# The second block's projections issued between the first block's units, in an mLSTM layer with two MLPs

## The chip, the cores and the metric

One NeuronCore of a Trainium2 chip runs the whole program. The metric is the device time of one execution in microseconds (us); the time of a kernel is the median of its runs. Engines: TensorE (PE in the rows; PEld is its weight load), VectorE (DVE), ScalarE (ACT), GpSimd (POOL) and SyncE (SP). All DMAs are issued by SyncE or ScalarE.

## The reference, cut to what matters

`x` is 4 x 1024 x 512, fp32.

```python
xn = layernorm(x)
h_in = rmsnorm(xn) * norm1
q, k, v, o_pre = h_in @ wq, h_in @ wk, h_in @ wv, h_in @ w_og      # 256, 256, 512, 512 columns, 8 heads
i, f = cap(h_in @ w_ig + b_ig), cap(h_in @ w_fg + b_fg)            # cap(z) = 15 * tanh(z / 15)
F = cumsum(log_sigmoid(f)); Dm = causal(F[s] - F[t] + i[t]); m = max_t(Dm)
C = (q @ k.T / sqrt(32)) * exp(Dm - m); h = (C / max(|sum C|, exp(-m))) @ v
x1 = xn + (sigmoid(o_pre) * rmsnorm_per_head(h)) @ w_out
mlp = (silu(h2 @ w_gate) * (h2 @ w_up)) @ w_down                   # h2 = rmsnorm(x1), 2048 hidden
ghost = the same form on xn, 1376 hidden, its three weights = lut[index], 16 values
out = x + x1 + mlp + ghost
```

## The kernel before

**Blocks.** The 4096 tokens are cut into eight blocks of 512 (four sequences, two halves each), and a block into four row groups of 128. Every fp32 matrix product is done as three products of rounded parts (high x high, high x low, low x high; `split`, L716 to L722), so a projection of one row group is twelve matmuls of 512 columns into one PSUM bank. The low part of an operand is made on VectorE or GpSimd by subtracting ScalarE's rounded copy.

**Stages of a block.** `front(at)` has the gate logits (L921, L922), twelve projections `proj(at, n)` (n = 0 to 3 queries and keys, 4 to 7 values, 8 to 11 output gates), the transposes of q and k (`q_k_T`, L767) and the gate rows: VectorE's running sum and running maximum over 512 tokens, the row factors and ScalarE's exponentials of them. Then come eight *units* (four row groups, two groups of four heads): `unit_1` (exponents L785, scores L794), `unit_2` (values: the read of the state kv L802 and the products L805) and `unit_3` (state update L813). VectorE masks, weights, adds and updates between them (L1652 to L1684) and GpSimd makes MX (L1967) and the weighted values (L1982). After two units a row group is normed (`norm_1`, `norm_2`), gated and transposed (`ho_T`); then the output projection (`out_proj`), the residual `x1_`, the row norm `h2_` and its transposes follow, and in the end the layer norm and transposes of the next block's rows (`ln_stats`, `ln_apply`, `x_T`).

**What is interleaved.** From the second block on, a block's units stand between the sixteen MLP tiles (gate, up and down products) of the block before: `tiles(at)`. The MLP of block n runs in `tiles` of block n + 1. The first block has no such tiles: its front, its units (`units_first` on every engine) and then the whole `front(SECOND)` stand one after the other, and the first block's last head transposes, output projection and h2 transposes are written into `front(SECOND)`. `FIRST`, `SECOND` and `TAIL` are the first two blocks and the pass that does the last block's MLP without any units. The ghost MLP of all eight blocks runs behind the tail. The index lookups of its weights (`look_up`, on ScalarE and VectorE) are spread over blocks 3 to 8 and the tail after a fixed plan.

**Order.** Each engine executes its own list in order; waits are on semaphores counted by `Steps`. So what an engine issues late in the list waits for all before it. The order of TensorE in the first units is written out by hand:

```python
for u in range(UNITS):
    if u + 1 < UNITS:
        unit_1(FIRST, u + 1)
    unit_2(FIRST, u)
    unit_3(FIRST, u)
```

**Buffers and queues.** The rows of the second block are loaded by ScalarE's queue in unit 0 (L1306) into `raw_gu`, normed by VectorE in units 1 to 3 and transposed in units 4 and 5. The value and output-gate weights (`vo_w`) share their place with the lookup's buffers `look_w` and the raw MLP weights `raw_mlp`; so SyncE reloads them from DRAM before each later block (`reload_vo(1)` values, `reload_vo(2)` output gates, L511). `reload_vo(2)` is issued in tile 15 of a block, behind the wait for the last look-up's store (L629 to L632). SyncE's loads of the MLP tiles are `load_gu` (L534) and `load_dn` (L540). The first MLP tiles' raw weights (`load_mlp`) are split into high and low parts once, by ScalarE (L1092) and GpSimd (L1943), and stored.

Of the kernel before, what the change touches and what calls it, by code (L numbers as in the profile page):

```python
# [150 lines left out]
def program(nc, x, w_attn, w_gates, norm1, b_gates, mh_w, norm2, w_mlp, lut, idx, out):  # L151
# [3 lines left out]
    with ctx:  # L155
# [17 lines left out]
        with nc.sbuf_tensor("raw_mlp", [P, 4, 3 * D], f32) as raw_mlp:  # L173
            pass
# [3 lines left out]

        raw_gu = sb("raw_gu", [P, 2, GU])
        raw_dn = sb("raw_dn", [P, D])  # L180
        with nc.sbuf_tensor("first_rows", [P, 8, D], f32) as first_rows:
            pass
# [5 lines left out]
        hm = sb("hm", [P, TOK])  # L188
        HH = [sb(f"hidden_{s}", [P, TOK], f32r) for s in ("hi", "lo")]
# [53 lines left out]
        def rows(half):  # L243
            o = XN[1 - half]
            return o[0:H, 3, :], o[0:H, 2, :], o[0:H, 1, :], o[:, 0, :]
        gts = ar[0:4 * H, :, :].rearrange("p a b -> p (a b)")
        ah = hn[0:H, :, :].rearrange("p a b -> p (a b)").bitcast(f32r)
        rwe = ex[:, :, :].rearrange("p a b -> p (a b)")
        qn = vw[:, :, :, :].rearrange("p a b c -> p (a b c)")[:, 0:2 * H * DQ].rearrange("p (a n) -> p a n", a=2)
# [3 lines left out]
        x_raw = raw_gu[:, :, :].rearrange("p a (b n) -> p (a b) n", b=2)  # L253
# [5 lines left out]
        h2_rows0 = [hr[:, :, :].rearrange("p a b -> p (a b)")[:, 0:D], raw_dn[:], th[:], hm[:]]  # L259
# [16 lines left out]
        ld_mlp = [sem(f"ld_mlp{i}") for i in range(5)]  # L276
# [31 lines left out]
        pool_pad = sem("pool_pad")  # L308

# [124 lines left out]
        def pair_stored(e, at, n):  # L434

            e.wait_ge(st_w, count(at, 16 * PER_PAIR, 16 * (n + 1)))

        def raw_slot(m):
            return m % 4 if m >= 2 else 4

        def raw_part(m):
            raw = raw_mlp[:, m % 4, :] if m >= 2 else raw_gu[:, :, :].rearrange("p a n -> p (a n)")[:, 0:3 * D]
            return raw.rearrange("p (g n) -> p g n", g=3)

        def raw_loads(m):
            return 16 * (m + 1 if m < 2 else (m - 2) // 4 + 1)
# [8 lines left out]
        def ho_bank(at, i):  # L455
            return A if not here(at, FIRST) else GB if i < NB - 1 else ACC[3]
# [32 lines left out]
        def _(sp):  # L489
            sp.sem_inc(ld_x[0], 16)  # L490
            for z in range(2):
# [22 lines left out]
            def load_mlp(m):  # L514
                dst = raw_part(m).rearrange("p g n -> p (g n)")
                sp.dma_start(dst, w_mlp[m]).then_inc(ld_mlp[raw_slot(m)], 16)
# [73 lines left out]

            def tiles(at):
# [4 lines left out]
                for t in range(NM):  # L596
                    if here(at, SECOND):
# [3 lines left out]
                        if 2 <= t and t + 3 < NM:  # L601
# [3 lines left out]
                    elif here(at, TAIL):  # L605
                        sp.wait_ge(st_w, (BATCH - 1) * 16 * PER_PAIR)
# [5 lines left out]
                    if t == 0 and not here(at, SECOND):  # L612
# [32 lines left out]
                if here(at, SECOND):  # L645
                    store_dn(NM - 1)
                    reload_vo(1)
                    reload_vo(2)
# [10 lines left out]
            sp.wait_ge(st_w, 16 * ((BATCH - 1) * PER_PAIR + LEFT))  # L659
# [3 lines left out]
            for z in range(2):  # L663
                sp.wait_ge(ld_vo[z], 32 + 32 * HALVES * (BATCH - 1))
# [47 lines left out]
        def _(pe):  # L712
# [20 lines left out]
            def proj(at, n):  # L733
# [16 lines left out]
                split(AB[n % 2][:], [pair(XH[at[1]], S_, k, toks(i)) for k in range(KT)],  # L750
# [1363 lines left out]
```

## Time and profile before

| what | value |
|---|---|
| median of 3 runs (lowest, highest) | 2504.74 us (2503.79, 2504.97) |
| the profiled execution's own time | 2502.98 us |
| its span (first to last instruction) | 2501.1 us, mean granted TensorE clock 0.989 |
| busy: PE, PEld, DVE, ACT, POOL | 97%, 78%, 50%, 37%, 24% |
| PE by 40 slices of the span, tenths | 7 in the first, 9 or more (as 9) in all others |
| chain that ended last | PE 86%, DVE 8%, issue 2%, ACT 2% |
| reloads `vo_w_hi`, `vo_w_lo` (1 MB each), issue to landing | 6.4 and 9.4 us |

The busy time of an engine is an average over stages; the rows further down are taken stage by stage. A matmul's record is about 0.39 us long while the next starts 0.23 us after it, since they are pipelined: TensorE's cost is read from start to start. The granted clock is the share of 2.4 GHz that the throttle passed; 0.50 is the level of 1.2 GHz.

### The profile page before, as it was taken

What the parts mean: (1) busy time and instruction counts of PE and PEld (TensorE: products, weight loads), DVE (VectorE), ACT (ScalarE), POOL (GpSimd) and SP (SyncE); (2) the same over time, 40 slices, a digit from 0 to 9 for tenths busy, and PEclk for the clock granted to TensorE, in tenths of its full rate; (3) what the DMA queues carried; (4) which work ended last, traced back from release to release, by engine and by line L of the source; (5) the groups of instructions that cost most, each with busy time, mean ns of one, the idle gap of its engine ahead of it and who ended that gap; (6) DMA issues with size and microseconds to landing.
All of it is one profiled execution on the core that took longest, in us unless ns stands there. A gap on an engine that the chain in (4) does not pass through costs nothing.

```text
span 2501.1 us, 33077 instructions
## 1 busy us (share of the span) xinstructions
PE 2425.6 (97%) x11376; PEld 1953.9 (78%) x11376; DVE 1255.8 (50%) x2209; ACT 915.5 (37%) x1683; POOL 611.8 (24%) x498
## 2 busy tenths in 40 slices
PE   7699999999999999999999999999999999999999
PEld 5477787787777777777777777878888888888887
DVE  5766635774675566467466657744222222222222
ACT  5243235445444444545353554554111111111111
POOL 2326442321322222122123213222111111111111
PEclk9699999999999999999999999999999999999999
DMA  4126572564456256445534734676768767867865
GB/s 157 59 70 234 205 295 98 177 217 168 154 195 241 106 176 230 162 155 194 216 135 164 272 129 150 213 290 223 262 242 288 269 239 272 284 236 261 288 220 200
DMA packets 115657, 509.39 MB, mean 204 GB/s; under 512 B 11136, under 2 KB 11136, under 8 KB 80160
## 3 DMA queue, kind: packets, MB, share of 16 engines
q1 hardware_dynamic: 109344, 495.94, 55.7%
q10 hardware_dynamic: 6144, 11.27, 1.4%
q8 instruction: 97, 1.59, 0.2%
q14 instruction: 72, 0.59, 0.1%
HBM read 419.48 MB, written 87.69 MB: 203 GB/s over the span
## 4 chain that ended last, share of the span: by engine, by line
PE 86%; DVE 8%; issue 2%; ACT 2%; DMA 1%; POOL 1%; DVEq 0%; SPq 0%; ACTq 0%; POOLq 0%
PE gate_bank L721 21%; PE up_bank L721 21%; PE acc L909 14%; PE bank_a L721 7%; PE acc L912 7%; PE bank_b L721 7%; PE bank_b L794 2%; PE bank_a L805 2%; DVE look_w L1486 1%; PE bank_b L802 1%; PE bank_a L756 1%; PE gate_bank L756 1%; ACT look_w L1135 1%; DVE hn L1712 1%; DVE st L1392 1%
## 5 line engine op out<-in xcount | busy, mean ns | idle before, releaser
L721 PE MATMUL up_bank<-act_hi,gud 128*128 128x512 f32 x1728 | 591.8, 403 | 0.0
L721 PE MATMUL gate_bank<-act_hi,gud 128*128 128x512 f32 x1728 | 576.2, 394 | 6.8 <-DMA gud<-mlp_parts 4.8
L1958 POOL TENSOR_TENSOR hidden_lo<-hm,hidden_hi 128x512 fp32r<-128x512 f32 x216 | 282.1, 1306 | 1145.4 <-ACT hidden_hi L1061 1145.4
L909 PE MATMUL acc<-gud,hidden_hi 128*128 128x512 f32 x1728 | 437.1, 395 | 0.9 <-ACT hidden_hi L1061 0.9
L1491 DVE SCALAR_TENSOR_TENSOR th<-th,gate_bank 128x512 f32<-128x512 f32 x216 | 147.9, 685 | 521.5 <-ACT th L1056 521.5
L1061 ACT ACTIVATE hidden_hi<-hm 128x512 fp32r<-128x512 f32 x216 | 135.9, 629 | 695.6 <-PE acc L912 684.7
L721 PEld LDWEIGHTS up_bank<-act_hi,gud 128*128 128x128 f32 x1728 | 324.6, 188 | 81.0 <-issue 13.5
L721 PEld LDWEIGHTS gate_bank<-act_hi,gud 128*128 128x128 f32 x1728 | 325.3, 188 | 79.7 <-DMA gud<-mlp_parts 5.2
L909 PEld LDWEIGHTS acc<-gud,hidden_hi 128*128 128x128 f32 x1728 | 320.0, 189 | 67.8 <-issue 3.5
L721 PE MATMUL up_bank<-act_lo,gud 128*128 128x512 f32 x864 | 337.7, 391 | 0.0
L721 PE MATMUL gate_bank<-act_lo,gud 128*128 128x512 f32 x864 | 337.6, 391 | 0.0
L1056 ACT ACTIVATE th<-gate_bank 128x512 f32<-128x512 f32 x216 | 128.7, 596 | 407.7 <-PE gate_bank L721 407.7
L1497 DVE SCALAR_TENSOR_TENSOR hm<-th,up_bank 128x512 f32<-128x512 f32 x216 | 148.5, 687 | 244.5 <-PE up_bank L721 240.2
L912 PE MATMUL acc<-gud,hidden_lo 128*128 128x512 f32 x864 | 231.5, 390 | 0.0
L1135 ACT ACTIVATE look_w<-look_w,lt,ld 128x512 f32<-128x512 int32 x280 | 216.1, 804 | 0.0
L721 PEld LDWEIGHTS up_bank<-act_lo,gud 128*128 128x128 f32 x864 | 162.3, 188 | 45.0 <-issue 13.4
L912 PEld LDWEIGHTS acc<-gud,hidden_lo 128*128 128x128 f32 x864 | 162.7, 188 | 34.2
L721 PEld LDWEIGHTS gate_bank<-act_lo,gud 128*128 128x128 f32 x864 | 162.8, 188 | 31.9
L1486 DVE COPY_PREDICATED look_w<-look_w 128x512 f32<-128x512 int32 x228 | 178.2, 825 | 10.6 <-ACT look_w L1125 4.5
L1910 POOL TENSOR_TENSOR rh<-sm,half_pow 128x8 f32<-128x8 f32 x32 | 62.1, 1940 | 189.1 <-DVE sm L1708 189.1
L1967 POOL TENSOR_TENSOR MX<-mhl,hm 40x1024 fp32r<-40x1024 f32 x32 | 64.0, 2001 | 173.7 <-DVE mhl L1601 168.2
L1949 POOL TENSOR_TENSOR look_w<-look_w 128x512 fp32r<-128x512 f32 x35 | 47.7, 1364 | 136.9 <-ACT look_w L1149 136.9
(286 smaller groups left out, 2979.2 us busy)
## 6 DMA issues: line engine op xcount, KB each, us to landing
gud<-mlp_parts SPq DMA_DIRECT2D x112, 1024.0 KB, 5.0
gud<-ghost_parts SPq DMA_DIRECT2D x88, 1024.0 KB, 5.3
gud<-mlp_parts SPq DMA_DIRECT2D x112, 512.0 KB, 3.7
gud<-ghost_parts SPq DMA_DIRECT2D x88, 512.0 KB, 4.2
ghost_parts<-look_w SPq DMA_DIRECT2D x35, 512.0 KB, 3.4
mlp_parts<-gud SPq DMA_DIRECT2D x16, 1024.0 KB, 3.9
vo_w_hi<-vo_parts SPq DMA_DIRECT2D x14, 1024.0 KB, 6.4
vo_w_lo<-vo_parts SPq DMA_DIRECT2D x14, 1024.0 KB, 9.4
```

The source lines that it names most:

```text
L721: mm = pe.matmul(dst, l[a], r[c], start=first and k == 0 and n == 0, stop=last and k == len(lhs) - 1 and n == 2)
L909: pe.matmul(ACC[i][:], HH[0][:, toks(i)], W3[:, z, 2, n, :], start=t == 0 and n == 0, stop=False)
L912: mm = pe.matmul(ACC[i][:], HH[1][:, toks(i)], W3[:, z, 2, 0, :], start=False, stop=t == last)
L1056: act.activation(th[:], GB[:], ACT.Tanh, scale=0.5).then_inc(of.tanh.sem, 1)
L1061: act.activation(HH[0][:], hm[:], ACT.Copy).then_inc(of.hid.sem, 1)
L1135: ins = act.activation(level_of(n, what), bit0(), ACT.Identity, bias=lt[:, 2 * what:2 * what + 1], scale=ld[:, what:what + 1])
L1486: dve.copy_predicated(level_of(n, lower), mask_of(n, k).bitcast(i32), level_of(n, upper)).then_inc(look_vec, 1)
L1491: dve.scalar_tensor_tensor(th[:], th[:], 1.0, GB[:], ALU.add, ALU.mult).then_inc(of.gated.sem, 1)
L1497: dve.scalar_tensor_tensor(hm[:], th[:], 0.5, UB[:], ALU.mult, ALU.mult).then_inc(of.hm.sem, 1)
L1910: pool.tensor_tensor(dst, src, half_pow[:, 0:n], ALU.pow).then_inc(stage.sem, 1)
L1958: pool.tensor_tensor(HH[1][:], hm[:], HH[0][:].bitcast(f32), ALU.subtract).then_inc(of.low.sem, 1)
L1967: pool.tensor_tensor(MX[0:n, :, :], mhl[0:n, j * P:(j + 1) * P].unsqueeze(1).to_broadcast([n, H, P]), hm32[0:n, 0:H].unsqueeze(2).to_broad ...
```

## The change

- TensorE: `front(SECOND)` is taken apart. Behind `unit_2` of the first block's unit u and ahead of its `unit_3` stand now the gates (u = 0), the projections 0 to 5 (u = 1 to 6), the logits' transposes (u = 2) and the q and k transposes (u = 3 to 6). Projections 6 to 11, the gate rows, the last head transposes, the output projection, the h2 transposes and the factors follow the units, in a new order.
- The second block's rows are loaded at the start (ScalarE's queue, behind the first block's), normed in `front(FIRST)` and transposed there.
- ScalarE, VectorE and GpSimd get the matching pieces of the second front inside and behind `units_first`. So that both blocks' data fit, the second block's values, q, k, gate rows and projections 0 to 7 get buffers and banks of their own.
- The raw MLP weights are kept in four slots inside the value and gate weights' place (slot order 0, 2, 1, 3). Tiles 0 and 1 are loaded behind the second block's value projections and split before and behind its gates; tiles 2 and 3 are loaded behind its gate projections.
- `reload_vo(2)` moves from tile 15 of a block to tile 0 of the next one, behind the store of the MLP rows; the tail has none, and what waited for it there waits for one less.

The diff, cut to its core:

```diff
@@ sync
-            wait(sp, vec_ln, FIRST, 0, f"xn{NB - 1}")
-            load_mlp(0)
             wait(sp, vec_xT, FIRST, NB - 1, "lo")
             store_xt(1, XH[1])
+            sp.wait_ge(st_vo, 64)
+            wait(sp, pe_v, SECOND, NB - 1)
+            for m in (0, 1):
+                load_mlp(m)
             wait(sp, vec_x1, FIRST, NB - 1, "x1")
             sp.dma_start(rows_of(x1_rows, 0), XN[0][:]).then_inc(st_x1, 16)
-            sp.wait_ge(mlp_lo[1], 1)
-            load_mlp(1)
-            sp.wait_ge(st_vo, 64)
             wait(sp, pe_o, SECOND, NB - 1)
-            for m in (2, 3, 4):
+            for m in (2, 3):
                 load_mlp(m)
...
                         sp.dma_start(rows_of(mlp_rows, first), XN[1 - half][:]).then_inc(st_mlp[1 - half], 16)
                         if not here(at, TAIL):
+                            pair_stored(sp, at, span_of(kind)[0] - 1)
+                            sp.sem_inc(sp_passed, 1)
+                            reload_vo(2)
                             wait(sp, vec_xT, mb, NB - 1, "lo")
...
-                        if t == NM - 1 and kind < 2:
-                            pair_stored(sp, at, stored - 1)
-                            sp.sem_inc(sp_passed, 1)
-                            reload_vo(2)
@@ tensor
+                    if n == 6 and here(at, FIRST):
+                        x_T(FIRST, 0, xn_first)
+                        x_T(FIRST, 1, xn_first)
+                factors(at)
+                if here(at, FIRST):
+                    x_T(FIRST, 2, xn_first)
+                    x_T(FIRST, 3, xn_first)
...
                 unit_2(FIRST, u)
+                if u == 0:
+                    gates(SECOND)
+                elif u < 7:
+                    proj(SECOND, u - 1)
+                if u == 2:
+                    natural(SECOND)
+                if 3 <= u < 7:
+                    q_k_T(SECOND, u - 3)
                 unit_3(FIRST, u)
                 if u in (3, 5, 7):
                     ho_T(FIRST, u // 2 - 1)
-                if u in (4, 5):
-                    for i in (0, 1):
-                        x_T(FIRST, 2 * (u - 4) + i, xn_first)
-
-            front(SECOND)
+            proj(SECOND, 6)
+            proj(SECOND, 7)
+            gate_rows(SECOND)
+            ho_T(FIRST, NB - 1)
+            proj(SECOND, 8)
+            for i in range(NB):
+                out_proj(FIRST, i)
+            proj(SECOND, 9)
+            for i in range(NB):
+                h2_T(FIRST, i)
+            factors(SECOND)
+            proj(SECOND, 10)
+            proj(SECOND, 11)
             tiles(SECOND)
@@ scalar
+            act.dma_start(xn_first, x[TOK:2 * TOK, :].rearrange("(i p) n -> p i n", p=P)).then_inc(ld_x[1], 16)
             gates_hi()
...
                 ho_T(FIRST, 2)
+                v(at, 2)
+                v(at, 3)
+                gate_rows(at)
+                ho_T(FIRST, NB - 1)
+                a_high(at)
+                o(at, 0)
+                act.wait_ge(vec_copy, NB)
+                for part in (0, 1):
+                    mlp_hi_(0, part)
+                exps(at)
+                o(at, 1)
...
+                o(at, 2)
+                o(at, 3)
+                wait(act, vec_rows, at, 0, "carry")
+                for part in (0, 1):
+                    mlp_hi_(1, part)
@@ vector
                 for i in range(NB):
                     dve.tensor_copy(XN[1][:, i, :], xn_first[:, i, :]).then_inc(vec_copy, 1)
+                ho_T(at, NB - 1)
+                gate_maxima(SECOND)
+                x1_(at, 0)
+                gate_factors(SECOND)
+                for i in range(1, NB):
+                    x1_(at, i)
+                for i in range(NB):
+                    h2_(at, i)
...
+                row_factors(SECOND)
+                for i in range(NB):
+                    open_gate(SECOND, i)
@@ gpsimd
                 norm_root(at, NB - 1)
+                for part in (0, 1):
+                    mlp_lo_(0, part)
                 for i in range(NB):
                     x1_root(at, i)
+                mx_(SECOND, 0)
+                for part in (0, 1):
+                    mlp_lo_(1, part)
```

## Rows read from the trace of the kernel before

**Rows 1.** Stretch: length, busy PE, PEld, DVE, ACT, POOL, clock, DMA share, GB/s.

```profile
59.00:125.00 66.00, 39.72 (x195) 25.79 (x196) 46.47 (x102) 20.51 (x51) 21.80 (x18) 0.71 0.15 55
```

**Rows 2.** TensorE in order: start us, us, line, tile, count, idle before and releaser.

```profile
66.38 0.71 PE L802 MATMUL bank_b<-kv,qkT 128*128 128x260 f32 x2
...
68.45 0.32 PE L813 MATMUL bank_b<-vw,kn 128*32 128x65 f32 x8 [0.52 <-DVE tt L1669]
...
71.03 0.70 PE L802 MATMUL acc<-kv,qkT 128*128 128x260 f32 x2 [0.54 <-DVE first_rows L1660]
...
96.04 0.71 PE L802 MATMUL bank_b<-kv,qkT 128*128 128x260 f32 x2 [2.44 <-DVE ct L1660]
...
103.08 0.80 PE L785 MATMUL bank_a<-MX,AL 128*128 128x512 f32 x1 [1.47 <-POOL MX L1967]
...
105.38 1.11 PE L802 MATMUL acc<-kv,qkT 128*128 128x260 f32 x2
...
120.68 1.23 PE L802 MATMUL acc<-kv,qkT 128*128 128x260 f32 x2 [3.38 <-DVE first_rows L1660]
...
182.35 0.79 PE L721 MATMUL up_bank<-act_hi,gud 128*128 128x512 f32 x1
```

**Rows 3.** ScalarE in order, start of the kernel: the first weights' copies.

```profile
11.12 1.33 ACT L1081 ACTIVATE qk_w_hi<-raw_gu,n 128x512 fp32r<-128x512 f32 x2 [0.70 <-DMA raw_gu<-w_attn]
```

**Rows 4.** Stretch during the first loads.

```profile
8.00:10.00 2.00, 0.00 (x0) 0.00 (x0) 1.21 (x8) 1.99 (x7) 0.66 (x1) 1.00 0.97 393
```

**Rows 5.** VectorE in order, the first block's running sum.

```profile
36.02 1.27 DVE L1586 TENSOR_TENSOR_SCAN xn<-one,gcar,xn 8x512 f32<-8x512 f32 x1 [7.05 <-ACT xn L1248]
```

**Rows 6.** TensorE in order, one row group's four transposes.

```profile
161.59 0.60 PE L756 MATMUL acc<-ident,hr 128*128 128x128 f32 x4
```

**Rows 7.** Stretch that holds one value projection of the first block.

```profile
41.12:43.84 2.72, 2.72 (x14) 2.25 (x12) 2.66 (x3) 0.69 (x1) 2.12 (x1) 1.00 0.00 0
```

**Rows 8.** VectorE in order: two key rows' steps, and the copies behind the units.

```profile
42.38 2.27 DVE L1608 TENSOR_TENSOR xn<-xn,mx 8x512 f32<-8x512 f32 x1
44.69 0.68 DVE L1610 TENSOR_TENSOR xn<-xn,mx 8x512 f32<-8x512 f32 x1
...
131.39 1.43 DVE L1762 COPY xn<-first_rows 128x512 f32<-128x512 f32 x4
```

**Rows 9.** Stretches: one residual step; all maxima and factors (see DVE's busy time).

```profile
140.88:143.08 2.20, 2.20 (x11) 1.81 (x10) 1.94 (x5) 0.00 (x0) 0.00 (x0) 1.00 0.00 0
154.90:162.89 7.99, 7.99 (x45) 6.74 (x44) 7.68 (x10) 4.19 (x9) 2.37 (x2) 1.00 0.30 100
```

**Rows 10.** GpSimd in order, the first MX.

```profile
41.72 2.39 POOL L1967 TENSOR_TENSOR MX<-mhl,hm 40x1024 fp32r<-40x1024 f32 x1 [26.84 <-DVE mhl L1601]
```

**Rows 11.** ScalarE in order, before the second block's first tile.

```profile
174.28 1.57 ACT L1092 ACTIVATE gud<-raw_gu 128x1024 fp32r<-128x1024 f32 x2
...
179.14 0.69 ACT L1212 ACTIVATE hm<-bank_a,r 128x512 f32<-128x512 f32 x1 [2.03 <-PE bank_a L721]
```

**Rows 12.** SyncE's DMA issues: one in a middle block, two at the tail.

```profile
574.78 0.40 SPq L616 DMA_DIRECT2D mlp_rows<-xn  x1
...
1631.88 0.34 SPq L554 DMA_DIRECT2D ghost_parts<-look_w  x1
...
1639.69 0.32 SPq L534 DMA_DIRECT2D gud<-mlp_parts  x1
```

**Rows 13.** TensorE in order: a middle block's ninth projection, the tail's first tiles.

```profile
596.50 0.39 PE L721 MATMUL bank_b<-vo_w_hi,act_hi 128*128 128x512 f32 x1
...
1649.26 0.80 PE L721 MATMUL gate_bank<-act_hi,gud 128*128 128x512 f32 x1 [4.78 <-DMA gud<-mlp_parts]
...
1656.78 1.98 PE L909 MATMUL acc<-gud,hidden_hi 128*128 128x512 f32 x8
```

**Rows 14.** ScalarE in order, the tail's first hidden copy.

```profile
1650.34 0.61 ACT L1061 ACTIVATE hidden_hi<-hm 128x512 fp32r<-128x512 f32 x1
```

**Rows 15.** Stretch at the start of the second block's front.

```profile
126.00:128.00 2.00, 2.00 (x6) 0.74 (x5) 1.92 (x3) 0.16 (x1) 0.00 (x0) 0.58 0.00 0
```

More of the change, by code:

```diff
@@ L749, in proj @@
                     wait(pe, act_o, at, n - 2 - 2 * NB)
-                split(AB[n % 2][:], [pair(XH[at[1]], S_, k, toks(i)) for k in range(KT)],
+                split(pj_bank(at, n)[:], [pair(XH[at[1]], S_, k, toks(i)) for k in range(KT)],
                       [(w_part(0, kind)[:, k, :], w_part(1, kind)[:, k, :]) for k in range(KT)])\
@@ L919, in front @@
                 tiles_left(pe, MLP.hm, at)
+                if here(at, SECOND):
+                    wait(pe, vec_rows, FIRST, 0, "factors")
                 for k in range(KT):
@@ L948, in front, with factors @@
                 mm.then_inc(pe_gates.sem, 1)
-                q_k_T(at, 2)
-                proj(at, 4)
-                q_k_T(at, 3)
-                for n in range(5, 9):
-                    proj(at, n)
-                    if n == 6 and here(at, SECOND):
-                        for i in range(NB):
-                            h2_T(FIRST, i)
+            def factors(at):
                 wait(pe, act_gates, at, 0, "exps")
@@ L967, in front @@
                 mm.then_inc(pe_gates.sem, 1)
+            def front(at):
+                gates(at)
+                if not here(at, FIRST):
+                    pe.wait_ge(mlp_lo[1], NM)
+                    down(MLP, previous(previous(at)), NM - 1, NM - 1)
+                proj(at, 0)
+                natural(at)
+                proj(at, 1)
+                q_k_T(at, 0)
+                proj(at, 2)
+                q_k_T(at, 1)
+                proj(at, 3)
+                gate_rows(at)
+                q_k_T(at, 2)
+                proj(at, 4)
+                q_k_T(at, 3)
+                for n in range(5, 9):
+                    proj(at, n)
+                    if n == 6 and here(at, FIRST):
[5 more added lines that the diff above has]
+                    x_T(FIRST, 3, xn_first)
                 for n in range(9, 12):
@@ new lines, in qk @@
+            def qk(at, i):
+                R1 = r1[at[1]]
+                bank = pj_bank(at, i)
+                wait(act, pe_qk, at, i)
+                if i >= 2:
+                    wait(act, pe_qkT, at, i - 2)
+                elif not here(at, SECOND):
+                    act.wait_ge(pe_unit.sem, pe_unit.before(at))
+                act.activation(qn(at, i), bank[:, 0:H * DQ], ACT.Copy, scale=R1[:, 1, i:i + 1]).then_inc(act_qk.sem, 1)
+                act.activation(kn_(at)[:, i, :], bank[:, H * DQ:], ACT.Copy, scale=R1[:, 0, i:i + 1]).then_inc(act_qk.sem, 1)
@@ new lines, in qkT_, with v @@
+            def qkT_(at, i):
+                wait(act, pe_qkT, at, i)
+                for z in range(2):
+                    act.activation(qkT_of(at)[:, z, :, i * P:(i + 1) * P],
+                                   GB[:, z * G * P:(z + 1) * G * P].rearrange("p (g n) -> p g n", g=G),
+                                   ACT.Copy).then_inc(act_qkT.sem, 1)
+            def v(at, i):
+                wait(act, pe_v, at, i)
+                if i == 0 and here(at, SECOND):
+                    act.wait_ge(pool_ones, 1)
+                act.activation(va_(at)[:, i * H * VS:(i + 1) * H * VS].rearrange("p (h d) -> p h d", h=H)[:, :, 0:DV],
+                               pj_bank(at, NB + i)[:].rearrange("p (h d) -> p h d", h=H), ACT.Copy,
+                               scale=r1[at[1]][:, 0, i:i + 1]).then_inc(act_v.sem, 1)
@@ new lines, in o, with front @@
+            def o(at, i):
+                wait(act, pe_o, at, i)
+                if i < 2:
+                    tiles_left(act, MLP.low, at)
+                else:
+                    wait(act, vec_o, at, i - 2)
+                act.activation(to[i % 2][:], AB[i % 2][:], ACT.Tanh, scale=r1[at[1]][:, 2, i:i + 1]).then_inc(act_o.sem, 1)
+            def front(at):
+                if looks(at) and at[1] == 0:
+                    load_idx(at, 0)
+                logits(at)
+                qk(at, 0)
+                if here(at, FIRST):
+                    weights_hi(2)
+                qk(at, 1)
+                qkT_(at, 0)
+                gate_logs(at)
+                qk(at, 2)
+                qkT_(at, 1)
+                qk(at, 3)
+                gate_rows(at)
+                qkT_(at, 2)
+                v(at, 0)
+                qkT_(at, 3)
+                a_high(at)
+                v(at, 1)
+                v(at, 2)
+                exps(at)
+                if here(at, FIRST):
+                    x_T(FIRST, 0)
+                    x_T(FIRST, 1)
+                v(at, 3)
+                if here(at, FIRST):
+                    x_T(FIRST, 2)
+                    x_T(FIRST, 3)
@@ L1263, in front @@
                 for i in range(NB):
-                    o(i)
-                    if i == 1:
-                        split(1)
-                if first:
+                    o(at, i)
+                if here(at, FIRST):
                     weights_hi(3)
@@ L2012, in tiles @@
                 done = 0
-                if here(at, SECOND):
-                    for m in (0, 1):
-                        for part in (0, 1):
-                            mlp_lo_(m, part)
-                if stage:
+                if stage and not here(at, SECOND):
                     mx_(at, 0)
```

407 lines of the change are left out of this document (184 added, 223 removed).

## The prediction

> **What bounds the kernel now.** I read the page first: TensorE is busy 97% of the span, and its row by slices is full everywhere except at the front. So a change can win only where TensorE waits. Second, the stretches [rows 1]: from 59 to 125 us, the units of the first block, TensorE is busy 39.7 of 66 us at a mean granted clock of 0.71, so for (1 - 0.71) / 0.5 = 58% of that time at the 1.2 GHz level. Third, TensorE in order of time through the units [rows 2]: the values of units 0 and 1 begin at 66.38 and 71.03, a cycle of 4.65 us with 0.52 us of waiting for VectorE in it; units 4 and 5 are 9.34 us apart (96.04 to 105.38), because the exponents wait for GpSimd's MX. The values of unit 7 begin at 120.68, and the second block's first up product, which I take as the end of the stage, at 182.35: 61.67 us later, in which nearly all of the second block's front and the first block's output projection run one after the other. Fourth, I looked for holes later on: one of 4.78 us stands at 1649, at the entry of the tail, where TensorE waits for a weight load.
>
> **The change, step by step.** All sums are made against the profiled execution, 2502.98 us (span 2501.1 and 1.9 around it); the median of the runs, 2504.74, lies 1.76 above it.
>
> **1. The first block's front gets longer.** The second block's 1 MB of rows is now loaded behind the first block's, ahead of the projection weights. Before, ScalarE already idles 0.70 us for the second half of those weights [rows 3], and the transposes follow on that engine, so a delay passes on whole. The engines move 393 GB/s there [rows 4], so 1 MB is 2.7 us: the cost lies between 0, if SyncE's weights are served first, and 2.7. I take 2.3, near the upper end, because the row of 393 GB/s shows no room and the request is issued first. The Trainium skill (DMA: Bandwidth & Descriptors, section on queues, rings and completion order) says that a DMA engine takes turns between the queues that have work, a packet from one and then one from the next. By that rule the weights' last packets come out nearly the whole 2.7 us late; no row of before has these two queues loaded together for long. The layer norm of those rows (statistics, square, apply) moves into VectorE's front; it costs nothing, because VectorE waits 7.05 us there for ScalarE's gate row [rows 5]; were that cover gone, its 5 to 6 us would delay the maxima. The sixteen transposes of the rows move too, four in 0.44 us of TensorE [rows 6] (next group 0.43 later), and here TensorE has no idle time: 1.8 us. Their low parts on VectorE and ScalarE copies lie in idle time. Front: 4.1 us later.
>
> **2. The units.** A projection, twelve matmuls, takes 2.72 us at full clock [rows 7]. Put between a unit's values and its state, it delays that state, the state's update and the masked exponents that VectorE does in order behind it. The 0.52 us wait [rows 2] is covered, so a plain cycle becomes 4.65 - 0.52 + 2.72 = 6.85 us; with eight gate matmuls instead (0.23 each, 1.8) 5.95; with 0.44 of q and k transposes 7.3; with the transposes of a finished pair besides 7.7. The two cycles that wait for MX stay at 9.34: the chain there runs through the norm on VectorE, the root and MX on GpSimd, and the projection fits under it (1.5 of values, 2.72 and 0.44 are 4.7, before the 7.0 at which 103.08 comes). Sum over seven cycles: 5.95 + 6.85 + 9.34 + 7.7 + 9.34 + 7.7 + 7.3 = 54.2, before 54.3 (120.68 - 66.38). So the units take as long as they did, with six projections, the gates and four groups of q and k transposes inside. The removed layer norm on VectorE is what pays for it. ScalarE's added copies (under 5 us a cycle, its logarithm's table loads among them) run a cycle ahead of their readers. GpSimd's fill of ones for the second block's values stands ahead of its first weighting, beside the gates: nothing. The two raw MLP loads move on SyncE behind the fourth value projection, as their buffers lie in its weights; 1.6 MB at the 393 GB/s of [rows 4] are 4 us, and ScalarE comes to split them some 7 us later: nothing, and each us over that would delay the factors. The clock is the unknown: at 1.2 GHz a projection would take 5.4.
>
> **3. From the last values to the first up product.** TensorE has left: two projections, the gate rows and head transposes, one projection, four output products, one projection (with the unit's own end 26.5 us), and then it waits for VectorE, which is late next. VectorE's chain, from 120.68 as zero: norm, gating and the four copies ended at 132.82, 12.1 us [rows 8], of which some 1.2 is the slow clock: 10.9. Then the head's low part 0.68, maxima and factors 7.99 and four residual steps of 2.20 [rows 9]: 28.4. GpSimd's split of the first MLP tile now runs beside this. A key row took 2.27 us beside GpSimd's MX, and its like 0.68 [rows 8, 10]; I add one such loss, 1.6; bounds 0 and three (three instructions), 4.8. The Trainium skill (SBUF — State Buffer, who interferes with whom) says that a VectorE instruction with two SBUF inputs and a GpSimd one that reads SBUF exclude each other for a whole instruction. By that rule the three would cost up to 4.8 and the sum would gain 3.2 less; the row shows one such case. Then four h2 rows, eight scale and low steps, the factors' copy and the first gate at no more than 0.68 each: 14 x 0.68 = 9.5, so 39.5. Now ScalarE: two tanh of 0.69, the second tile's split of 1.57 that used to stand ahead of them, and 2.5 us from the last tanh's end to the up product as before (179.83 to 182.35) [rows 2, 11]. Together 39.5 + 1.4 + 1.6 + 2.5 = 45.0, against 61.67: 16.7 us gained. TensorE's own path (two more projections, the factors and the gate product behind 32.7) is shorter by some 2.
>
> **4. The tail.** Before, SyncE issues the store at 1631.88, waits for it, issues the output gate's reload and only then tile 1's load at 1639.69 [rows 12]. The reload moves into the next block's first tile, which the tail has not, and with it goes the wait, so that load is issued near 1632.3 and the hole of 4.78 us closes. The next limit is ScalarE: its hidden copy at 1650.34, behind the look-ups that hang on VectorE, does not move, ends at 1650.95, and the down product starts there instead of at 1656.78 [rows 13, 14]: 5.8 us gained, 4.78 of hole and the rest slow clock behind it.
>
> **5. The six other blocks.** There the reload goes behind the store of the MLP rows, at 574.78 in one of them, past that store and ahead of the activation store on SyncE. It is needed by the ninth projection at 596.50 [rows 12, 13], 21.7 us later. Two reloads take under 10 on the page: no cost. If it came later than that, the excess would count six times.
>
> Sum: -4.1 + 0.1 + 16.7 + 5.8 = 18.5 us; 2502.98 - 18.5 = 2484.5, and 1.76 more for the median: 2486.2, written 2486.
>
> **The rivals.** **A, the clock (slower).** Place: the units. If the 1.2 GHz level that the rows show for 58% of that stretch held throughout, every plain cycle would gain 2.7 of projection and 1.3 of values, and the two others 2.5: 5 x 4.0 + 2 x 2.5 = 25 us, so 18.5 - 25 = -6.5 and 2511. It is slower from the point where three quarters of the cycles are slow. For it: the row of 0.71. Against it: the wait gaps shrink, since each cycle now holds over 4 us of dense matmuls, and the second front's dense start brings the clock up at 126 to 128 us (0.58, then full) [rows 15]. Half of it, 12 us, gives 2498.5. **B, the tail's load is not what holds it.** If the load comes late for another reason, 5.8 us are missing: 2492. Against it: nothing but the reload stands between 1631.88 and 1639.69. **C, VectorE's chain is longer.** The end of the stage hangs on one engine's order, 39.5 us long; if GpSimd stops it three times and the norm keeps its 12.1, it is 4.4 longer: 2490.5. For it: 14 steps one behind the other. **D, the change does not do what it says:** the projections only move TensorE's idle time, as VectorE's chain would end the stage at the same time anyway. Then only the tail is gained and the front is lost: 2504.74 - 5.8 + 4.1 = 2503. Against it: that chain could not start before 124 for want of logits, and 20 us of TensorE work stood in it. **E, better:** the load hides and no port is lost: 2482.
>
> **How the numbers follow.** Chances: the forecast with C and E around it 0.76 (its own range 2480 to 2492), B 0.08, half of A 0.09, A 0.03, D 0.04. The time is the forecast's, 2486. The range goes from 2478 (E, with 3 to 4 us of the h2 and scale steps, which I bounded from above, and some 1 us of cycle) to 2497, which takes in B and C together (2496.5), and leaves out A, most of its half, D and about as much as that again of what I can't see: some 0.18. A change of 0.2%, 5 us, is about what a measurement of this kernel can tell from none, so faster means under 2499.7: forecast, B and half of A, 0.93. Within 0.2%: D, 0.04. Slower: A, 0.03.
>
> **What would show it.** In the profile after: a first projection some 2 us later (step 1); seven unit cycles of 6 to 9 us at a granted clock near 1 (step 2); VectorE without gaps from the last unit to the gates, TensorE waiting for h2 rows (step 3); no hole at the tail's second tile (step 4); no wait of projections on reloads (step 5). Wrong: a clock near 0.5 through the units, ScalarE late with q or k copies, or a first projection that did not move.

## The result and the profile after

The changed kernel takes 2496.5 us, the median of 9 runs (2492.55 to 2499.0), beside 2504.96 us for the kernel before in 9 runs on the same chip (2502.78 to 2508.15). The ratio is 0.9965, with a 95% interval of 0.9956 to 0.9974: 8.5 us gained, not the 18.5 that were forecast. The profiled execution took 2494.94 us (span 2492.8, mean granted clock 0.992), 8.3 us of span under that of before.

First TensorE in order of time: the first transposes, the first block's units (the rows that answer to [rows 2]), the end of the stage and the tail (to [rows 13]). Columns: start, us, line, tile, count, idle before and what ended it.

```profile
14.34 1.09 PE L775 MATMUL bank_b<-ident,xn 128*128 128x128 f32 x4 [14.34 <-DVE xn L1484]
...
72.02 1.11 PE L819 MATMUL bank_b<-kv,first_rows 128*128 128x260 f32 x2
...
78.42 0.71 PE L819 MATMUL acc<-kv,first_rows 128*128 128x260 f32 x2 [0.68 <-DVE first_rows L1732]
...
85.10 0.71 PE L819 MATMUL bank_b<-kv,first_rows 128*128 128x260 f32 x2 [0.47 <-DVE ct L1732]
...
92.15 0.50 PE L802 MATMUL bank_a<-MX,AL 128*128 128x512 f32 x1 [2.07 <-POOL MX L2051]
...
94.66 1.24 PE L819 MATMUL acc<-kv,first_rows 128*128 128x260 f32 x2 [1.15 <-DVE first_rows L1732]
...
98.25 0.63 PE L740 MATMUL acc<-qk_w_hi,act_lo 128*128 128x512 f32 x1
98.68 0.63 PE L740 MATMUL acc<-qk_w_hi,act_hi 128*128 128x512 f32 x1
...
104.64 0.71 PE L819 MATMUL bank_b<-kv,first_rows 128*128 128x260 f32 x2 [0.52 <-DVE ct L1732]
...
111.69 0.50 PE L802 MATMUL bank_a<-MX,AL 128*128 128x512 f32 x1 [1.99 <-POOL MX L2051]
...
129.76 0.70 PE L819 MATMUL acc<-kv,first_rows 128*128 128x260 f32 x2 [2.07 <-DVE first_rows L1732]
...
161.85 1.12 PE L775 MATMUL acc<-ident,ar 128*128 128x128 f32 x4 [3.57 <-DVE ar L1591]
...
176.18 0.79 PE L740 MATMUL up_bank<-act_hi,gud 128*128 128x512 f32 x1
...
1642.29 0.47 PE L740 MATMUL gate_bank<-act_hi,gud 128*128 128x512 f32 x1 [0.63 <-DVE th L1562]
...
1647.94 2.08 PE L931 MATMUL acc<-gud,hidden_hi 128*128 128x512 f32 x8
```

The reader is to see the projection at 98: its products start 0.43 us apart, where 0.23 is the full clock. It stands behind two waits, 2.07 us for GpSimd's MX and 1.15 for VectorE. Units are counted from 0 here, as in the prediction: the values of units 3 and 4 are 9.98 us apart (94.66 to 104.64). (Some of the expectations below call the values at 94.66 and 113.77 those of units 4 and 6; it is the exponents ahead of these values that belong to units 4 and 6.) From the first values to unit 7's it is 57.74 us (72.02 to 129.76), to the up product another 46.42 (176.18).

The stretch of [rows 1] now, with the same columns: length, busy PE, PEld, DVE, ACT, POOL, clock, DMA share, GB/s.

```profile
59.00:125.00 66.00, 54.19 (x261) 37.46 (x260) 36.13 (x75) 28.54 (x71) 18.12 (x15) 0.87 0.06 26
```

TensorE is busy 54.2 of 66 us, before 39.7; the clock rose from 0.71 to 0.87, not to 1.

The start of the kernel, ScalarE in order, where [rows 3] stood:

```profile
10.80 1.28 ACT L1120 ACT_TABLE_LOAD   x1 [10.80 <-DMA raw_dn<-w_gates]
12.10 0.90 ACT L1120 ACTIVATE gates_w<-raw_dn,n 128x16 fp32r<-128x16 f32 x4
12.90 2.55 ACT L1131 ACTIVATE qk_w_hi<-raw_gu,n 128x512 fp32r<-128x512 f32 x4
```

The loads of the first 30 us in the changed kernel: queue, count, KB, us from issue to landing.

```profile
first_rows<-x ACTq DMA_DIRECT2D x1, 1024.0 KB, 8.6
...
raw_dn<-w_gates SPq DMA_DIRECT2D x1, 32.0 KB, 7.0
```

And the same small load in the kernel before:

```profile
raw_dn<-w_gates SPq DMA_DIRECT2D x1, 32.0 KB, 3.4
```

ScalarE no longer idles between the weight copies (four in a row at 12.90); it stands still ahead of them, for the 32 KB of gate weights. VectorE's layer norm waits for ScalarE's copy of these, and the first transposes, at 14.34, for that norm. In the kernel before they start at 10.53.

The stretch behind the units, VectorE in order:

```profile
143.06 0.69 DVE L1793 TENSOR_TENSOR act_lo<-gate_bank,act_hi 128x512 fp32r<-128x512 f32 x1 [2.43 <-ACT act_hi L1338]
...
148.60 1.72 DVE L1654 SCALAR_TENSOR_TENSOR mhl<-mx,mhl 8x512 f32<-8x512 f32 x1
...
162.50 2.12 DVE L1591 TENSOR_SCALAR first_rows<-xn,rs 128x512 f32<-128x512 f32 x1
```

The second and third are long where GpSimd is at work beside them (its split of the first MLP tile, 4.24 us from 148.49, and MX, 2.17 us from 162.17); the like of the second takes 0.68 alone, and that of the third 0.44.

The tail on SyncE's queue, beside [rows 12]:

```profile
1629.05 0.34 SPq L576 DMA_DIRECT2D ghost_parts<-look_w  x1
1629.61 0.32 SPq L556 DMA_DIRECT2D gud<-mlp_parts  x1
```

The load follows the store by 0.56 us instead of 7.8. TensorE's hole of 4.78 us is gone (0.63 at 1642.29), and the down product starts at 1647.94 instead of 1656.78.

### The profile page after: what moved, and what is told of

It reads as the page before. It is cut to its first block and busy times, and to the rows that moved or that the text cites. A ratio compares the mean times of both kernels' runs of the same rounds, so it can differ in the third digit from the quotient of the medians.

```text
span 2492.8 us, 33084 instructions
## 1 busy us (share of the span) xinstructions
PE 2425.2 (97%) x11376; PEld 1952.6 (78%) x11376; DVE 1256.1 (50%) x2209; ACT 914.8 (37%) x1683; POOL 611.2 (25%) x499
```

## The experiments

All but two start from the changed kernel. A ratio is to the kernel before. Intervals are some 3 us to either side, so what one edit is worth is read from its profile; the ratio says whether the whole agrees.

**1. The rows' load later.**

```diff
-            act.dma_start(xn_first, x[TOK:2 * TOK, :]...)
             gates_hi()
             weights_hi(0)
+            act.dma_start(xn_first, x[TOK:2 * TOK, :]...)
```

> The changed kernel with one edit: ScalarE issues the load of the second block's rows behind the copies of the first projection's weights (12.4 us) instead of behind the first block's rows. Theory (the 1 MB load delays the 32 KB load of the gate weights, 3.4 to 7.0 us from issue to landing, and ScalarE's table load, VectorE's layer norm and the transposes all stand behind it): the gate weights land in about 3.4 us again, the first transposes start near 10.5 instead of 14.34 us, the units' start and everything behind it come 3.8 us sooner, and the time falls by 3 to 4 us from the changed kernel's 2496.5, to about 2493. Rival (the first projection's own weights are what waits, as my prediction said): they land later by what the rows' load takes, so ScalarE waits ahead of its weight copies whichever comes first, and the first transposes stay at 13 us or later. Second rival (the new layout or the extra layer norm delays the front): no change at 14.3.

Measured: 2492.08 us, ratio 0.9947 (0.9934 to 0.9961). The gate weights land in 4.5 us, and ScalarE and TensorE start sooner:

```profile
8.18 1.28 ACT L1120 ACT_TABLE_LOAD   x1 [8.18 <-DMA raw_dn<-w_gates]
```

```profile
11.71 1.08 PE L775 MATMUL bank_b<-ident,xn 128*128 128x128 f32 x4 [11.71 <-DVE xn L1484]
```

2.6 of the 3.8 us come back. This execution was the slowest of the five (2495.99 us), and of its gain only 0.5 us is left at the first up product (175.68 us for 176.18), since the units and the stretch behind them took longer in it; so the 4.4 us between the medians are not shown by this profile. In the two combined versions below, with the same edit, the transposes start at 10.87 and 11.76; in five other profiles without it between 13.66 and 14.80. So the load of 1 MB is what delays the start, through the small load behind it. Both rivals fall. The rest of the longer front, 41.12 us from gates to first exponents before and 42.70 after, I put down to the moved transposes (1.6 us); other profiles of either kind have a microsecond more (42.36 before, 43.57 in this one), for a reason not looked into.

**2. MX ahead of the norm's root.**

```diff
-                    if u in (1, 3, 5):
-                        mx_(at, u // 2 + 1)
+                    if u == 1:
+                        mx_(at, 1)
+                    if u in (2, 4):
+                        mx_(at, u // 2 + 1)
                     if u in (2, 4, 6):
                         norm_root(at, u // 2 - 1)
```

> The changed kernel with one edit: GpSimd makes MX of row groups 2 and 3 ahead of the norm's root instead of behind it, as soon as the exponents that read the MX before are out. Theory (the two waits of 2.07 and 1.99 us for MX, and the 1.2 GHz stretch that follows each, are what step 2 missed): no wait for MX in units 4 and 6, no products at 0.43 us apart in the projections behind them, no 1.9 us state update on VectorE beside MX; the two cycles of 9.56 and 9.98 us and the one of 8.86 fall to 7 to 8.2, and the units end 5 to 8 us sooner; time about 2490. Rival (the clock falls through the units whatever the waits are, since TensorE is less than full there): the waits go, but projections still run at 0.43 us apart; 2 to 3 us gained, 2494. Second rival (VectorE's norm, which now gets its root 2 us later, is the next bound): less than 1 us gained.

Measured: 2491.79 us, ratio 0.9949 (0.9936 to 0.9963). TensorE through unit 3:

```profile
94.11 0.71 PE L819 MATMUL acc<-kv,first_rows 128*128 128x260 f32 x2 [1.65 <-DVE first_rows L1732]
94.66 1.00 PE L822 MATMUL acc<-va,first_rows 128*128 128x65 f32 x8
95.47 0.48 PE L740 MATMUL acc<-qk_w_hi,act_hi 128*128 128x512 f32 x1
95.78 0.39 PE L740 MATMUL acc<-qk_w_lo,act_hi 128*128 128x512 f32 x1
96.01 0.40 PE L740 MATMUL acc<-qk_w_hi,act_lo 128*128 128x512 f32 x1
...
101.37 0.70 PE L819 MATMUL bank_b<-kv,first_rows 128*128 128x260 f32 x2 [0.52 <-DVE ct L1732]
```

The MX waits are gone, the projection runs at 0.23 us, and the cycle behind unit 3's values takes 7.26 us instead of 9.98. All seven take 51.29 us instead of 57.74 (56.17 in the second profile of the changed kernel, run 9). VectorE's update of the state, 1.91 us beside MX in the changed kernel (at 90.47), takes 0.59. As the theory said; but this edit takes away wait and slow clock together.

**3. TensorE kept at work through the wait.** Eight products are added whose result is overwritten.

```diff
+                if u in (3, 5):
+                    wait(pe, vec_unit, FIRST, u - 1, "heads")
+                    filler(A, 8)
                 if u + 1 < UNITS:
                     unit_1(FIRST, u + 1)
```

> The changed kernel with the waits for MX left as they are, but eight products of 512 columns, whose result is overwritten, put into TensorE's list ahead of the exponents of units 4 and 6, so that TensorE runs through the wait. It tells the clock from the wait. Theory (the slow stretch follows from TensorE's standing idle in that wait): the values of units 4 and 6 start at the same distance from unit 3 and 5 as before (9.5 and 9.1 us, since MX, the mask and the weights come no sooner), but the projections behind them run at 0.23 us from start to start, so the cycles that hold them get 2 to 3 us (unit 4) and 1 to 1.5 us (unit 6) shorter; time 3 to 4 us under the changed kernel's, about 2493. Rival (the clock falls for another reason, such as the sum of work over a longer stretch): the projections behind stay at 0.43 us, and the time stays at 2496 or rises.

Measured: 2489.94 us, ratio 0.9941 (0.9928 to 0.9955). TensorE at the same place:

```profile
89.59 2.11 PE L816 MATMUL bank_a<-qk_w_hi,act_hi 128*128 128x512 f32 x8
91.73 0.50 PE L802 MATMUL bank_a<-MX,AL 128*128 128x512 f32 x1
...
94.24 0.70 PE L823 MATMUL acc<-kv,first_rows 128*128 128x260 f32 x2 [1.15 <-DVE first_rows L1739]
...
96.14 0.40 PE L740 MATMUL acc<-qk_w_hi,act_lo 128*128 128x512 f32 x1
96.37 0.40 PE L740 MATMUL acc<-qk_w_hi,act_hi 128*128 128x512 f32 x1
...
101.50 0.70 PE L823 MATMUL bank_b<-kv,first_rows 128*128 128x260 f32 x2 [0.52 <-DVE ct L1739]
```

Unit 3's values come as late as in the changed kernel against unit 2's (9.55 us, was 9.56), and the cycle behind them falls from 9.98 to 7.26 all the same. So the wait for MX and the clock are two losses, and the clock follows from TensorE standing idle: work that computes nothing wins the 2.7 us back, 1.2 in the value products and 1.5 in the projection, of which seven products had run slow. The rival, a clock that falls whatever the waits are, is out. The medians are 6.6 us apart, more than this place explains; up to the first up product the profile is 2.6 and 3.6 us ahead of the two profiles of the changed kernel, and the rest is open.

**4. The reload put back.** One part of the change undone.

```diff
-                            pair_stored(sp, at, span_of(kind)[0] - 1)
-                            sp.sem_inc(sp_passed, 1)
-                            reload_vo(2)
...
+                        if t == NM - 1 and kind < 2:
+                            pair_stored(sp, at, stored - 1)
+                            sp.sem_inc(sp_passed, 1)
+                            reload_vo(2)
```

> The changed kernel with one part undone: the output gates' weights are reloaded in tile 15 of the block before, behind the wait for the last look-up's store, as in the kernel before. Theory for the tail (step 4): SyncE's load of the tail's second tile waits behind that reload again, the hole of 4.8 us before the tail's second gate product is back, and the tail takes 5 to 6 us longer. Theory for the blocks (step 5, predicted at nothing, measured at 3.3 us lost over the six middle blocks in one profile): if the moved reload causes it, the blocks get 3 us shorter in all here, the instruction fetch at the two loop ends goes from 3.2 and 3.6 us back to 2.8 and 3.0, and the time is only 2 to 3 us above the changed kernel's 2496.5. Rival (the 3.3 us are the difference between two executions and have no cause in the change): the blocks keep their length within 1 us, and the time is 5 to 6 us above, 2502.

Measured: 2500.89 us, ratio 0.9980 (0.9971 to 0.9989), 4.4 above the changed kernel. The hole is back:

```profile
1649.40 0.79 PE L742 MATMUL gate_bank<-act_hi,gud 128*128 128x512 f32 x1 [4.98 <-DMA gud<-mlp_parts]
```

The blocks are not shorter (1073.69 us from the third block's first gate product to the last block's, which is five of the six blocks; 1072.07 in the changed kernel), and the loop ends wait 3.62 and 3.45 us. So the reload explains the tail and not the blocks. This profile also shows the second place of the slow clock: the h2 wait of 3.58 us is followed by the eleventh projection 0.43 us apart (166.65, 167.07), and VectorE then waits 2.03 us for the last output gate; it has 48.60 us from unit 7's values to the up product.

```profile
166.65 0.63 PE L742 MATMUL bank_b<-vo_w_lo,act_hi 128*128 128x512 f32 x1
167.07 0.63 PE L742 MATMUL bank_b<-vo_w_hi,act_lo 128*128 128x512 f32 x1
```

```profile
174.16 0.69 DVE L1682 SCALAR_TENSOR_TENSOR xn<-hm,mhb 128x512 f32<-128x512 f32 x1 [2.03 <-ACT hm L1281]
```

**5. The kernel before once more**, for a second profile.

> The kernel before, unchanged, for a second profile of it. It tells what of the small differences of single profiles is the difference between executions. Theory (the blocks' 3.3 us of step 5 have no cause in the change): from the second block's successor to the last block's front this execution takes 1071 to 1074 us, as five profiles of the changed kernel and its variants do (1071.7 to 1073.7), not the 1068.85 of the first profile of before; the waits at the two loop ends are anywhere from 2.8 to 3.9 us. Rival (the change costs the blocks 3 us, by its code or its buffers): 1068 to 1070 us again, and 2.8 to 3.0 us at the loop ends. The first transposes start near 10.5 us by either, and the hole at the tail is there.

Measured: 2508.64 us in one run, span 2506.8. The first gate products of the third and of the last block:

```profile
357.40 0.40 PE L921 MATMUL up_bank<-act_hi,gates_w 128*32 128x512 f32 x1
...
1429.23 0.40 PE L921 MATMUL up_bank<-act_hi,gates_w 128*32 128x512 f32 x1
```

That is 1071.83 us, 3.0 more than the first profile, and the loop ends wait 3.30 and 3.86. The kernel before has the blocks' length of the changed one in this execution: the first profile was a short one. The rival falls.

**6. The reload's move alone**, made on the kernel before (the diff of 4 the other way round, with the counts of the store's semaphore shifted as in the changed kernel).

> The kernel before with one part of the change alone: the reload of the output gates' weights goes from tile 15 of a block into tile 0 of the next, and the tail has none. Theory (step 4 stands by itself): the hole of 4.78 us before the tail's second gate product closes to under 1 us, the down product behind it starts 5.5 us sooner against the tail's first tile, and with the blocks unchanged the time is 5 to 6 us under the kernel before, a ratio of 0.9978. Rival (the moved reload costs the middle blocks 3 us): a ratio of 0.999, and blocks that are 3 us longer in the profile.

Measured: 2500.03 us, ratio 0.9979 (0.9969 to 0.9988): 4.9 us gained. The wait before the tail's second gate product is 0.63 us, and the blocks take 1071.48. Step 4 stands by itself, and the move costs the blocks nothing that these profiles can tell.

**7. Two projections moved into waits.**

```diff
+                if u == 7:
+                    proj(SECOND, 6)
                 unit_2(FIRST, u)
...
-            proj(SECOND, 6)
             proj(SECOND, 7)
...
             proj(SECOND, 9)
+            proj(SECOND, 10)
             for i in range(NB):
                 h2_T(FIRST, i)
             factors(SECOND)
-            proj(SECOND, 10)
```

> The changed kernel with two products moved into TensorE's waits: the seventh projection goes ahead of the last unit's values (a wait of 2.07 us for VectorE, after which that projection ran at 0.43 us from start to start), and the eleventh ahead of the h2 transposes (a wait of 3.57 us, after which the last two projections run slow in three of four profiles and VectorE waits 2.0 us for the last output gate). Theory (each wait costs twice, as a wait and as a slow stretch behind it): values of unit 7 come 0.5 to 0.8 us later, but the stretch from them to the first up product falls from 46.4 to 48.6 us to 41 to 43 us; VectorE's own chain ends it; 3 to 4 us gained in the time, 2493. Rival (VectorE's chain alone sets that stretch, and TensorE's waits cost nothing): the up product comes no sooner than 176 us less what the run's front is earlier, and the time stays at 2496.

Measured: 2492.15 us, ratio 0.9945 (0.9932 to 0.9959). Both waits are gone (the only one left among the h2 transposes is 0.75 us), and from 145 to 160 us the clock is 1.00. From unit 7's values to the up product it is 44.23 us, over the 41 to 43 that I expected; from the first values to the up product 101.67, against 103.4 to 105.4 in four profiles without the edit, so 1.7 to 3.7 gained. VectorE's chain ends the stretch now, with ScalarE's last copies behind it, for which TensorE waits 1.86 us. The edit takes away wait and slow clock together, so what each cost here is not told apart.

**8. The three edits together.**

> The changed kernel with the edits of three runs together: the rows' load behind the first weights' copies, MX ahead of the norm's root, and the two projections moved into TensorE's waits. Theory (the losses lie in three stretches one behind the other): the gains add, 2 to 3 us at the start, 4 to 5 in the units and 3 to 4 behind them, so about 2486, a ratio near 0.9925 to before. Rival (each gain ends in a wait for VectorE that another edit would have met anyway): no better than the best single edit, 2490.

Measured: 2483.77 us, ratio 0.9916 (0.9902 to 0.9929), 21.2 us under the kernel before and faster than both. The gains add. One slow stretch is left, again behind unit 3's values, which wait 1.66 us:

```profile
88.09 0.70 PE L819 MATMUL acc<-kv,first_rows 128*128 128x260 f32 x2 [1.66 <-DVE first_rows L1733]
...
89.99 0.61 PE L740 MATMUL acc<-qk_w_hi,act_lo 128*128 128x512 f32 x1
90.40 0.63 PE L740 MATMUL acc<-qk_w_hi,act_hi 128*128 128x512 f32 x1
```

**9. The changed kernel once more.**

> The changed kernel, unchanged, for a second profile of it. Theory (the sizes of the steps are those of the change, with a spread of a microsecond or two where a slow stretch of TensorE falls longer or shorter): first transposes at 13.7 to 14.8 us; waits of 2.0 us for MX ahead of units 4 and 6 and products at 0.43 us behind the first of them; 46 to 49 us from unit 7's values to the first up product; no hole at the tail; 1071 to 1074 us for the blocks. Rival (the first profile was a special one): the cycle behind unit 4 under 8 us, or the units under 55 us.

Measured: 2493.18 us in one run. Transposes at 13.86; waits for MX of 2.07 and 1.99; a cycle of 10.00 us behind unit 3's values; 56.17 us for the units; 47.22 from unit 7's values to the up product; blocks of 1071.71. The cycle behind unit 5's values takes 7.25 us, and 7.25 to 7.27 in the three variants with both waits left alone, where the first profile had 8.86: that one belonged to its execution.

**10. VectorE's small work behind the weights**, on top of 8.

```diff
                     weights(at, u)
+                    if u == 3:
+                        gate_sums(SECOND)
+                    if u in (5, 7):
+                        ho_T(at, u // 2 - 2)
...
-                    if u == 2:
-                        gate_sums(SECOND)
-                    if u in (4, 6):
-                        ho_T(at, u // 2 - 2)
```

> The combined version with two more edits on VectorE: the second block's gate sums (four small operations and two copies, 1.0 us) and the low parts of the first two head transposes (0.68 us each) go behind the weights of the next unit instead of ahead of them. In the combined run TensorE still waits 1.66 us ahead of unit 4's values and 1.24 us ahead of unit 6's, and behind the first of them nine products ran at 0.43 us apart, which they did not in the run with MX early alone. Theory (those waits are VectorE's order, and the slow stretch hangs on the wait): the waits fall to about 0.6 us, the cycles of 8.2, 8.8 and 7.9 us to 7.2 to 7.4 us each, 1.5 to 3 us gained, 2481 to 2482. Rival (ScalarE's logarithm tables or the head transposes, which then come later, end the cycle instead): no gain, 2484.

Measured: 2482.08 us, ratio 0.9908 (0.9892 to 0.9925). TensorE at units 3 and 4:

```profile
88.75 0.71 PE L819 MATMUL acc<-kv,first_rows 128*128 128x260 f32 x2 [0.63 <-DVE first_rows L1733]
...
95.99 0.70 PE L819 MATMUL bank_b<-kv,first_rows 128*128 128x260 f32 x2 [0.52 <-DVE ct L1733]
```

The waits fall to 0.63 and 0.64 us, the cycles to 7.18, 7.24 and 7.29, and the units take 50.17 us. The time is 1.7 us lower, within the spread of the two: the profile shows the edit, the time alone would not.

## Why the prediction was wrong, and where it was right

The table has the gain of each step in us. The first pair is the two profiles that were there at first; the repeats take in the second profiles of both kernels and the variants that leave the step alone (tail_only for before, reload_back for after).

| step | forecast | first pair | with the repeats |
|---|---|---|---|
| 1, to the first values | -4.1 | -5.6 | -5.0 to -5.9 |
| 2, seven cycles | +0.1 | -3.4 | -3.4 to -0.1 |
| 3, last values to up product | +16.7 | +15.3 | +13.1 to +15.4 |
| 4, tail | +5.8 | +5.5 | 4.4 and 4.9 by two times |
| 5, six blocks (repeats: five of them) | 0 | -3.3 | -4.8 to +0.1 |

The first pair sums to 8.5, the 8.3 of the spans within rounding. No single step holds the whole shortfall. By the means of three profiles on either side, the gains are -5.4, -1.9, +14.3 and, for the blocks, -1.8: against the forecast 1.3, 2.0, 2.4 and 1.8 us are missing, and 0.9 to 1.4 at the tail.

**Step 2 is the step that failed.** I put "the two cycles that wait for MX stay at 9.34" and plain cycles at 5.95 to 7.7 with the clock as the unknown. The MX cycles came out so (9.56 and 9.13), though "stay" was a misreading: in the kernel before the two took 10.31 and 9.34. But I let each wait cost only itself. Behind the first MX wait the next cycle, forecast at 7.7, took 9.98, 10.00 and 10.14 us in three profiles; run 3 gives 2.7 us of it back by keeping TensorE at work and changing nothing else. Of the 3.5 us that the first pair falls short, 2.3 lie there, and 1.2 behind the second MX wait, which was followed by slow products in the first profile alone. That is rival A at one place instead of throughout: my reason against it, that the gaps shrink and each cycle holds dense matmuls, holds for most cycles and fails at that one. Before, little work stood behind that wait; the change put a projection there.

**Step 1 had the wrong cause and a size 1.5 us too small in the first pair.** I named the first projection's weights and 2.3 us. They were in time; the 32 KB of gate weights were late by 3.6, and the table load, the norm and the transposes by 3.8 (run 1). The Trainium skill (DMA: Bandwidth & Descriptors, section Queues, rings and completion order) says that a DMA engine takes turns between the queues that have work; the rise from 3.4 to 7.0 us agrees, and by that rule every load on the other queue is late, not only the large one that I looked at. The rest, put down to the moved transposes, is 1.6 for 1.8 forecast. Rival E, the hidden load, falls with this.

**Step 3 was right in its mechanism and short in size.** The stretch is VectorE's chain, and TensorE waits for h2 rows as forecast. Norm, gating and copies took 10.9 us, as forecast. What was missing goes with the same clock once more, by its place and not by an experiment that parts it from the wait: in the first profile the seventh projection ran slow behind a wait of 2.07 us, and VectorE waited 2.43 for the head copies behind it; in reload_back and three more it was the projections behind the h2 wait of 3.6, and VectorE waited 2.0 for the last output gate. VectorE had three instructions beside GpSimd's that took about 3.1 us more than their like in all (1.04, 0.39 and 1.7), where I had one case of 1.6 and a bound of 4.8: part of rival C.

**Step 4 was right**, about a microsecond too large by the times: hole closed, down product at the end of ScalarE's hidden copy. **Step 5 was right as far as can be told**: no projection waits for the reload, and before's second profile has the same length. The sum was made against a short execution: its 3 us in the blocks were no property of the kernel. Open is 0.2 us in the third block, 212.19 in all three profiles with the old front and 212.39 to 212.50 in the nine with the new.

Rivals B and D are out: the load was what held the tail, and the stage ends 6.2 us sooner even so. With the load and the waits mended (run 8) the whole comes to 21.2 us, in the size of what was forecast; that is another kernel than the one forecast for.

## What to carry to other kernels

Cost a wait of TensorE together with what stands behind it: where a change moves dense work behind a wait, ask for the price of that work at the slow clock, here 0.43 us a product for seven of twelve, and move the work into the wait instead. When a large load is issued earlier, look at the smallest load that shares the time, and at who is queued behind that one. Before a change of 0.3% is judged step by step, take a second profile of the kernel before: here 3 us of apparent loss were the difference between two executions.

## What was not expected of the hardware

Short waits were enough for the 1.2 GHz level. The wait of 2.07 us for MX and the one of 1.15 behind it were followed by products 0.43 us apart in all five profiles that have both with nothing put into them. The pair ahead of unit 5's values, 1.99 and 0.73 us, was followed by them in one of the same five. The same code with a wait of 1.65 us was followed by the full clock in one execution (run 2, at 95.78) and by the slow one in another (run 8, at 90.40): for one wait the profile of one execution doesn't tell the next.

A VectorE instruction with a single tensor input, the scaling of an h2 row, took 2.12 us beside GpSimd's MX, and 0.44 next to it without. The Trainium skill (SBUF — State Buffer, section Who interferes with whom) says that such an instruction can run in a mode that takes both of VectorE's port pairs, one of which is GpSimd's, and then the one that comes first keeps the other out to its end. The rows agree: MX began first, at 162.17, and ended at 164.34, and VectorE's instruction, begun at 162.50, ended at 164.62.

Two executions of the kernel before differ by 5.7 us of span (2501.1 and 2506.8), in the units, at the loop ends and in the blocks.
